# Moving the low part of the transposed-score bias into the contraction rows of a windowed-attention kernel

### What does this kernel compute?

```python
xn = _ln(x, norm1_g, norm1_b)
xs = jnp.roll(xn, (-SS, -SS), axis=(1, 2))
xw = xs.reshape(B, H//WS, WS, W//WS, WS, C).transpose(0, 1, 3, 2, 4, 5).reshape(-1, N, C)
q, k, v = split_heads(xw @ qkv_w + qkv_b)
attn = jnp.einsum('bhnd,bhmd->bhnm', q * SCALE, k)
attn = softmax(attn + rpb[None] + MASK)
out = jnp.einsum('bhnm,bhmd->bnhd', attn, v) @ proj_w + proj_b
x1 = shortcut + unshift(out)
return x1 + gelu(_ln(x1, norm2_g, norm2_b) @ fc1_w + fc1_b, approximate=False) @ fc2_w + fc2_b
```

### What was edited?

- `t_scores` no longer issues the matrix product with the low bias table. The second product of each window takes its stationary operand from a new tile `KB` in place of `KAg`. Rows 0 to 47 of `KB` are a copy of the keys of `KAg`; its rows 48 and up, and rows 100 and up of `KAg`, hold rows of the identity, written once. The matching rows of `Qh` hold the low bias, written at the first two units and again at the first two of the last strip (`EDGE` = unit 56).
- The rows 0 to 47 of `KB` are filled by one more DMA per unit, on SyncE's queue, after ScalarE has made `KAg` for that unit.
- `KAg` is written in rows 0 to 99 and the low level of the queries in rows 0 to 47 only.
- VectorE expands the low bias into two blocks at the start (four copies before step 0, four more in steps 1 to 4); the second is saved to DRAM and read back at the last strip. SyncE places these rows by DMAs in steps -3 to 1, 4 and 55 to 57.
- The scaled copy of the row maxima, `m16`, moves from VectorE (after the query blocks) to ScalarE (before the fourth exponential).
- On TensorE `scores(t, 1)` is issued before the eight transposes of `otok` and no longer after them; on VectorE the second maximum comes after the sum of the layer norm and no longer before it.

The constants come first, with their values worked out in the code: `KROWS` is 98, `LOW` 48, `ROWS` 96.

```diff
+KROWS = TROW + G
+BLR = HP * UW * N
+PLACES = ((slice(LOW, ROWS), 1, slice(0, LOW)), (slice(KROWS, FULL), 1, slice(GP, GP + FULL - KROWS)),
+          (slice(KROWS, KROWS + 16), 0, slice(GP + FULL - KROWS, GP + FULL - KROWS + 16)),
+          (slice(KROWS + 16, KROWS + 19), 0, slice(GP + FULL - KROWS + 16, AP_)),
+          (slice(KROWS + 19, KROWS + 20), 0, slice(LOW, LOW + 1)))
...
+            def place_in_q(par, rows):
+                for hp in range(HP):
+                    sp.dma_start(QAB[par][LOW + hp:ROWS:HP, 1, :, :].rearrange("p w n -> p (w n)"),
+                                 rows[hp:LOW:HP, hp * UW * N:(hp + 1) * UW * N]).then_inc(s_rowq, 16)
...
+            def second_block(u, par):
+                sp.wait_ge(s_kg[1], done(u))
+                sp.dma_start(KB[par][0:LOW, :, :, :].rearrange("p w g n -> p (w g n)"),
+                             KAg[par][0:LOW, :, :, :].rearrange("p w g n -> p (w g n)")).then_inc(s_kb[par], 16)
...
+                if isinstance(t, int) and t == 0:
+                    sp.wait_ge(s_expanded, 1)
...
+                    if not (isinstance(t, int) and t == 0):
+                        second_block(t, par)
                     wait(sp, s_pv, PAIRS * done(t - 2))
...
+                if exists(t):
+                    act.wait_ge(s_max, PAIRS // 2 * done(t))
+                    wait(act, s_mtp, done(t - 1))
+                    nc.scalar.activation(m16[:, 0:HP * UW].rearrange("p (a w) -> p a w", a=HP),
+                                         rowmax[:, :, :].rearrange("p w a -> p a w"), ACT.Copy, bias=LOGP * SB / SM,
+                                         scale=-1.0 / SM).then_inc(s_m16, 1)
                 if exists(t - 1):
                     exp(t - 1, 3)
...
+                        pe.wait_ge(s_kb[upar], 8 * (u - upar) + 16)
...
                     bias_pair(bank, bt_h, wrapped(u, late), p, True)
-                    bias_pair(bank, bt_l, wrapped(u, late), p, False)
                     for w in range(2):
                         for level in range(2):
                             i = nc.tensor.matmul(bank[:, w * COLS:(w + 1) * COLS],
-                                                 KAg[upar][:, 2 * p + w, :, :].rearrange("p g n -> p (g n)"),
+                                                 (KAg, KB)[level][upar][:, 2 * p + w, :, :].rearrange("p g n -> p (g n)"),
                                                  Qh[upar][:, level, :, 2 * p + w, :], start=False, stop=True, skip_group_check=True)
...
+                if exists(t):
+                    wait(pe, s_mT, done(t - 1))
+                    scores(t, par, 1)
                 if exists(t - 3):
...
-                if exists(t):
-                    wait(pe, s_mT, done(t - 1))
-                    scores(t, par, 1)
...
+            def expand_low(strip, part):
+                rows = low_rows[strip].rearrange("p a (i w) n -> p a i w n", i=2)
+                if part < HP:
+                    return nc.vector.tensor_copy(rows[:, part, :, 0:NWX - 1, :],
+                                                 bt_l[:, 2 * strip, part * N:(part + 1) * N].unsqueeze(1).unsqueeze(1)
+                                                 .to_broadcast([AP_, 2, NWX - 1, N]))
...
-                if exists(t):
-                    rmax(2)
                 if exists(t + 3):
                     dve.wait_ge(s_x[new], 8 * (t + 3 - new) + 16)
                     ln_sum(dve, t + 3, t + 4)
+                if exists(t):
+                    rmax(2)
...
+                if isinstance(t, int) and t == -1:
+                    dve.wait_ge(s_tables, 1)
+                    for part in range(HP):
+                        expand_low(0, part)
+                    expand_low(0, HP).then_inc(s_expanded, 1)
...
-                if exists(t):
-                    dve.wait_ge(s_max, PAIRS // 2 * done(t))
-                    nc.vector.tensor_scalar(m16[:, 0:HP * UW].rearrange("p (a w) -> p a w", a=HP),
-                                            rowmax[:, :, :].rearrange("p w a -> p a w"), -1.0 / SM, LOGP * SB / SM,
-                                            ALU.mult, ALU.add).then_inc(s_m16, 1)
```

More of the change, by code:

```diff
@@ L63 @@
 FRONT = 2
+KROWS = TROW + G
+BLR = HP * UW * N
+KB_AT = 2 * (WCOLS + WF1)
+PLACES = ((slice(LOW, ROWS), 1, slice(0, LOW)), (slice(KROWS, FULL), 1, slice(GP, GP + FULL - KROWS)),
+          (slice(KROWS, KROWS + 16), 0, slice(GP + FULL - KROWS, GP + FULL - KROWS + 16)),
+          (slice(KROWS + 16, KROWS + 19), 0, slice(GP + FULL - KROWS + 16, AP_)),
+          (slice(KROWS + 19, KROWS + 20), 0, slice(LOW, LOW + 1)))
 def exists(u):
@@ L101, in sem @@
             return ctx.enter_context(nc.semaphore(name))
-        xres = sb("xres", [PT, UNITS, CH * C], f32)
+        xres_all = sb("xres", [AP_, UNITS, CH * C], f32)
+        xres = xres_all[0:PT, :, :]
         nmean = sb("nmean", [PT, UNITS, CH], f32)
@@ L119, in swin_block_kernel @@
         xtok = sb("xtok", [PT, CH, FULL], f16)
-        hT_all = sb("hT_all", [FULL, DEEP, CH * PT], f16)
-        htok_all = sb("htok_all", [PT + 1, DEEP - 1, CH * FULL], f16)
+        hT_flat = sb("hT_all", [FULL, KB_AT + UW * FULL], f16)
+        hT_all = hT_flat[:, 0:DEEP * CH * PT].rearrange("p (d n) -> p d n", d=DEEP)
+        htok_all = sb("htok_all", [FULL, DEEP - 1, CH * FULL], f16)
         hT = [hT_all[:, i, :].rearrange("p (c n) -> p c n", n=PT) for i in range(DEEP)]
@@ L176, in swin_block_kernel @@
         s_kg = [sem(f"k_blocks_of_group{g}_ready") for g in range(G)]
+        s_kz = sem("k_groups_cleared")
+        s_kb = [sem(f"second_k_blocks_ready{i}") for i in range(2)]
+        s_expanded = sem("bias_low_expanded")
+        s_saved = sem("last_strip_bias_saved")
+        s_rowq = sem("bias_low_rows_in_q_placed")
+        s_rows = [sem(f"bias_low_rows_in_blocks_placed{i}") for i in range(2)]
+        s_ident = [sem(f"identity_rows_placed{i}") for i in range(2)]
         s_vz = sem("k_blocks_cleared")
@@ L333, in swin_block_kernel @@
         w32, wqkv = room[0:HL, 0:WCOLS], room[0:HL, WCOLS:WCOLS + WF1]
[L334 to L337, removed]
+        tables32 = htok_all[:, :, :].rearrange("p d n -> p (d n)").bitcast(f32)
+        mask32 = tables32[0:AP_, 0:4 * COLS].rearrange("p (k n) -> p k n", n=COLS)
+        rpb32 = tables32[0:AP_, 4 * COLS:6 * COLS].rearrange("p (k n) -> p k n", n=COLS)
+        w2f = tables32[:, 6 * COLS:6 * COLS + 3 * C].rearrange("p (k n) -> p k n", n=C)
         gain = sba("gain", [2 * C, 2], f32)
@@ L347, in swin_block_kernel @@
         xT = [sba(f"xT{i}", [HL, UW, GP], f16) for i in range(2)]
+        KB = [hT_flat[:, at:at + UW * FULL].rearrange("p (w g n) -> p w g n", g=G, n=GP) for at in (KB_AT, 0)]
+        low_rows = [xres_all[:, UNITS - 8 + 4 * i:UNITS - 4 + 4 * i, :].rearrange("p u c -> p (u c)").bitcast(f16)[:, 0:BLR]
+                    .rearrange("p (a w n) -> p a w n", a=HP, n=N) for i in range(2)]
+        strip_rows = nc.dram_tensor("strip_rows", (AP_, BLR), f16, kind="Internal").ap()
         QAB = [sba(f"QAB{i}", [FULL, 2, UW, N], f16) for i in range(2)]
@@ L424, in clear_blocks, with place_in_blocks, place_identity, place_constants @@
                     sp.dma_start(flat, zeros[:, 0:8 * PAIRS * HP * CP]).then_inc(s_zero, 16)
+            def place_in_q(par, rows):
+                for hp in range(HP):
+                    sp.dma_start(QAB[par][LOW + hp:ROWS:HP, 1, :, :].rearrange("p w n -> p (w n)"),
+                                 rows[hp:LOW:HP, hp * UW * N:(hp + 1) * UW * N]).then_inc(s_rowq, 16)
+            def place_in_blocks(par, rows):
+                for hp, others in ((0, slice(1, 3)), (1, slice(0, 3, 2)), (2, slice(0, 2))):
+                    src = rows[hp:LOW:HP, :].rearrange("p (a m) -> p a m", a=HP)[:, others, :]
+                    sp.dma_start(Qh[par][LOW + hp:ROWS:HP, 1, others, :, :].rearrange("p a w n -> p a (w n)"), src)\
+                      .then_inc(s_rows[par], 16)
+                for dst, level, src in PLACES[1:]:
+                    sp.dma_start(Qh[par][dst, level, :, :, :].rearrange("p a w n -> p (a w n)"), rows[src, :]).then_inc(s_rows[par], 16)
+            def place_identity(par, level):
+                for dst, at, src in PLACES:
+                    if at == level:
+                        n = dst.stop - dst.start
+                        sp.dma_start((KAg, KB)[level][par][dst, :, :, :].rearrange("p w g n -> p w (g n)"),
+                                     idt[src, :].unsqueeze(1).to_broadcast([n, UW, FULL])).then_inc(s_ident[par], 16)
+            def place_constants(par):
+                sp.dma_start(KB[par][TROW:KROWS, :, :, :].rearrange("p w g n -> p (w g n)"),
+                             KAg[par][TROW:KROWS, :, :, :].rearrange("p w g n -> p (w g n)")).then_inc(s_ident[par], 16)
+            def place_identities():
+                sp.wait_ge(s_kz, 1)
+                sp.wait_ge(s_const, NCONST)
+                for par in range(2):
+                    place_identity(par, 0)
```

(71 more changed lines are left out.)

### Where does the old version spend its time?

One profiled execution on the slowest core, in us unless ns is written; L12 is line 12 of the kernel. 1 busy time (PEld: TensorE's weight loads), 2 busy tenths in 40 slices (PEclk: granted clock), 3 DMA queues, 4 the chain that ended last, 5 costly groups with the idle time before them and its releaser, 6 DMA issues. The chain is left out here.

```text
span 993.8 us, 45261 instructions
## 1 busy us (share of the span) xinstructions
PE 939.2 (95%) x16004; PEld 753.7 (76%) x16004; DVE 892.8 (90%) x2003; ACT 764.9 (77%) x1736; POOL 781.9 (79%) x981
## 2 busy tenths in 40 slices
PE   2699999999999999999999999999999599999998
PEld 1378888888888888888888888888887356666665
DVE  7779999999999999999999999999987679999997
ACT  3488888888888888888888888888886545555554
POOL 6278888888888888888888888888886867777771
PEclk9999999999999999999999999999999669999999
DMA  5122322222222222222222222223222135555555
GB/s 194 47 72 78 79 76 67 67 73 79 74 76 67 67 73 79 74 76 67 67 73 79 74 76 67 67 74 82 73 64 52 26 81 113 119 118 117 113 117 107
DMA packets 140117, 80.61 MB, mean 81 GB/s; under 512 B 106035, under 2 KB 139092, under 8 KB 140070
## 3 DMA queue, kind: packets, MB, share of 16 engines
q1 hardware_dynamic: 139750, 79.91, 32.6%
q10 hardware_dynamic: 320, 0.07, 0.0%
HBM read 10.48 MB, written 9.63 MB: 20 GB/s over the span
## 5 line engine op out<-in xcount | busy, mean ns | idle before, releaser
L474 POOL TENSOR_TENSOR pl<-p 113x294 f16<-113x294 f32 x512 | 348.4, 692 | 51.5 <-ACT p L569 40.7
L916 DVE TENSOR_REDUCE rowmax<-banks 113x12 f32<-113x588 f32 x256 | 192.6, 752 | 45.3 <-PE banks L727 45.1
L744 PE MATMUL banks<-Qh,KAg 128*128 128x147 f16 x2048 | 217.6, 227 | 0.0
L569 ACT ACTIVATE p<-banks 113x294 f32<-113x294 f32 x512 | 207.7, 420 | 9.0 <-PE banks L744 6.2
L744 PEld LDWEIGHTS banks<-Qh,KAg 128*128 128x128 f16 x2048 | 166.2, 96 | 31.0
L760 PE MATMUL banks<-Vb,p 113*128 113x36 f16 x3072 | 183.5, 180 | 0.9 <-POOL pl L474 0.9
L760 PE MATMUL banks<-Vb,pl 113*128 113x36 f16 x1536 | 169.1, 180 | 0.0
L760 PEld LDWEIGHTS banks<-Vb,p 113*128 113x128 bf16 x3072 | 161.6, 97 | 1.1 <-POOL pl L474 1.1
L713 PE MATMUL banks<-bs_h,idt 113*128 113x294 f16 x512 | 146.6, 293 | 13.9 <-DVE mT L942 3.4
L1154 ACT ACTIVATE gel<-banks 128x448 f32<-128x448 f32 (+1 forms) x192 | 91.0, 511 | 84.9 <-PE banks L1185 84.0
L713 PE MATMUL banks<-bt_h,idt 113*128 113x294 f16 x512 | 148.2, 289 | 2.1 <-DMA Qh<-mT 1.4
(11 more groups left out here) (148 smaller groups left out, 2703.0 us busy)
## 6 DMA issues: line engine op xcount, KB each, us to landing
Qh<-QAB SPq DMA_DIRECT2D x192, 98.0 KB, 2.2
Vb<-Vn SPq DMA_DIRECT2D x256, 54.0 KB, 2.0
xres<-in_x SPq DMA_DIRECT2D x64, 147.0 KB, 2.2
KAh<-KA SPq DMA_DIRECT2D x192, 49.0 KB, 1.9
out_y<-ybuf SPq DMA_DIRECT2D x64, 147.0 KB, 2.4
Qh<-KAh SPq DMA_DIRECT2D x4, 588.0 KB, 4.9
Qh<-mT SPq DMA_DIRECT2D x128, 4.6 KB, 2.2
Vb<-KAh SPq DMA_DIRECT2D x2, 432.0 KB, 5.4
```

What stands on the lines that cost most here:

```text
L474: nc.gpsimd.tensor_tensor(pl[p % 4][:, :, :, 0:N].rearrange("p a w n -> p (a w) n"), p32[p % 4][:, :, :, 0:N].rearrange("p a w n -> p (a w ...
L569: nc.scalar.activation(p32[p % 4][:, :, :, 0:N].rearrange("p a w n -> p w a n"), src, ACT.Exp, scale=1.0 / SB).then_inc(s_exp, 1)
L744: i = nc.tensor.matmul(bank[:, w * COLS:(w + 1) * COLS], KAg[upar][:, 2 * p + w, :, :].rearrange("p g n -> p (g n)"), Qh[upar][:, level, : ...
L916: nc.vector.tensor_reduce(rowmax[:, 2 * p:2 * p + 4, :].rearrange("p (k w) a -> p k (w a)", k=2), sc[0:AP_, :, 0:2 * COLS].rearrange("p k ...
```

### What were the times without the change?

| what | us |
|---|---|
| median of 3 runs (lowest, highest) | 995.58 (993.55, 998.1) |
| profiled execution, its own time | 995.58 |
| its span in the trace | 993.8 |
| TensorE matmul busy | 939.2 (95%) |
| TensorE weight load busy | 753.7 (76%) |
| VectorE busy | 892.8 (90%) |
| ScalarE busy | 764.9 (77%) |
| GpSimd busy | 781.9 (79%) |

### What did the forecast say?

TensorE, busy 197.83 of 200 us, was taken to bound the attention phase, with VectorE as limit afterwards. From 995.6 us, minus 35 us gained there, plus 6 us for start and last strip: 967 us, range 948 to 986 us.

### What happened to the run time?

Slower: a run takes 1.9% more time than it did.

The changed kernel took 1015.11 us (median of 4 runs, 1013.66 to 1015.98) against 996.84 us for the kernel before on the same chip: a ratio of 1.0191, 95% interval 1.0173 to 1.0209. It is slower by 18 us, where 967 us had been forecast.

A forecast was written before the change was run, and what follows sets the result against it.

The forecast's parts named there:

- I allow 6 us: Start and last strip: SyncE's wait for the expanded bias and many small DMAs were expected to add 6 us.
- a period of about 10.85 us: Attention phase, steady state: time per unit falls from 11.43 to about 10.85 us, not 10.35, since some waits stay.
- put at nothing: Attention phase: the two changes of order and the added DMA per unit were counted as no gain or cost.
- the new limit: Attention phase after the change: VectorE, needing 10.35 us a unit, takes over from TensorE as what limits the period.
- The way to the other side: SyncE's queue: the new copy waits behind ScalarE's second key block, stalling 1.1 us a unit; about 1,005 us, chance slower 0.07.
- the ceiling of 1.02 us: TensorE, attention phase: eight removed products per unit at 0.13 us each are worth at most 1.02 us, 61 us in all.
- the expected gain of 0.58 us: Attention phase: 0.58 us saved per unit after waits that stay, 35 us in all.

### Why was the prediction wrong?

**The main cause.** The change saves 0.20 us a unit in the steady state, 9.8 us between units 6 and 55, and pays more than that for putting the low bias into the contraction rows: twenty transfers at the start and twenty at the last strip, issued one by one on SyncE, whose queue also carries every unit's operands. With all forty left out, and the waits for them, the same kernel took 992.8 us; with them it took 1015.1 us, so they cost 22.3 us. With only the last strip's twenty left out it took 1001.4 us, so those cost 13.7 us, and those at the start 8.6 us.

**What was right.** One product of 294 columns per pair did vanish, VectorE's copy of 0.21 us did move to ScalarE (0.25 us there), and the added copy of key rows did cost nothing in the steady state: with the copy kept and only the scaled maxima and the two orders put back, the period (the mean time from one unit's maxima to the next's) was 11.41 us, that of the old kernel with nothing but the low product removed (11.40 us). The MLP's instructions are the same; from the last unit's maxima to the end took 229.1 us before and 231.1 us after, but 229.1 us again in the run whose only edit is a shorter sum on VectorE, so this is no clear cost of the change.

**The step that failed most: "I allow 6 us" for the start and the last strip.** Measured were 11.3 us of delay by unit 6 and 15.5 us more at units 56 to 59, 26.8 us in all; less the 9.8 us won back between, that makes 17.0 of the 18 us by which the kernel became slower. The prediction named SyncE's single queue as the danger, but looked for it in the copy that recurs. It should have priced the placements by the queue: each full one holds SyncE for 0.58 us on average, twenty of them for 11.6 us at the strip, where the fourteen issues of an ordinary unit already take 8.6 of 11.26 us. Ten fall into one step, so that the queue has 13.9 us to issue there. Three idle times of TensorE at the strip, 13.6 us together, show what came of it:

- 3.07 and 5.33 us, because the most urgent entry of the queue, the two rows of the maxima, stood behind the placements. Those of unit 56 were copied by VectorE at 690.3 us and issued at 696.49. (At the place of the 3.07 us TensorE waits 1.7 us even without the placements.) The same happened at the start (5.30 us idle, unit 1's rows issued 9.2 us later than before).
- 5.20 us, because the changed TensorE program waits at the end of step 57 until unit 57's placements have landed, ahead of products that do not read them. They were issued up to 711.36 us and TensorE went on at 713.60. Had this wait stood at the first product that reads the rows, part of the 5.20 us might have been spared; no run moved it alone.

After the second and third TensorE ran at about half clock (0.50 and 0.56 granted), an estimated 2.5 and 2.2 us of full-clock time in the two stretches of 5 us; that is more than the 3.0 us still missing from the 16.6 us by which these four steps exceed the period, so not all of it can have cost time.

The same twenty transfers with one small row each held the queue 5.9 us in place of 11.6, and the kernel took 1006.6 us: loss and issuing time fell together, about 1 us for 1 us (0.9 with the small rows, 1.2 with the full ones, by the medians). Of the first two waits it can be said that the late entry had not yet been issued, so there the queue's time is what held it. How much of a placement's time on the queue depends on its bytes or its rows is open: a run that keeps the bytes and takes away only the issues was not made.

As to issuing, the Trainium skill, page "Perfetto Trace Analysis", section "What 'DMA-bound' means", says that the time on an issuing engine's sequencer track is descriptor generation and not the moving of data, and lists it as a limit of its own. The timeline agrees as far as it goes: from 684 to 696 us the queue was issuing nearly all the time while the DMA engines were busy for a share of 0.40, hardly more than the 0.38 of an ordinary stretch.

With all placements left out, 4.3 us of delay by unit 6 remain. About 3 us of them come at unit 1, where the rows of the maxima wait in the same queue behind identity rows and constants of the new key block (2.63 us). The 6 us would have covered these; it had nothing in it for forty placements.

**The second step that failed: "a period of about 10.85 us".** It was 11.26 us. The sum took TensorE as the limit because it was busy 197.83 of 200 us, and then took the next busiest engine as the new one. Neither was the limit. With only the low product removed from the old kernel, 1.02 us of TensorE's time per unit, the period fell by 0.06 us and the kernel from 996.6 to 992.0 us. The busy share had misled: a matrix product of 294 columns stands in the trace with 0.29 us though the next one starts after 0.13 us, so each can hide up to 0.16 us of idle time behind it, and a TensorE that waits a little and often looks full. With the product gone TensorE still showed 190.92 of 200 us busy. That hand-offs between the engines set the period is read from the waits: in the old order VectorE and TensorE passed two banks of scores back and forth (VectorE waited 16.7 us for scores in 300 us, and 18.5 us with the product gone). The prediction had seen this wait and took 0.44 of the 1.02 us off for what stays of it and others; 0.96 us went when only the product was removed. The new orders and the moved copy, of which the orders had been put at nothing, took this wait away (1.2 us) and gained 0.15 us together (which of them, no run parted), and waits came up elsewhere: 9.3 us before the key block, 5.6 of them behind ScalarE.

**VectorE was not "the new limit" by its total work either.** Shortening one of its operations by 0.23 us a unit left the period at 11.26 us and the time at 1014.2 us; VectorE waited 0.23 us longer for ScalarE's half of the normalised input. The timeline shows a turn through both engines, 5.3 us on VectorE and 5.8 us on ScalarE. That this turn alone holds the period is not shown: no run shortened ScalarE's part.

**The way to the other side** was forecast as a stall at every unit and 1,005 us. The queue was the right one and the direction too, but no unit in the steady state stalls on it (its steps alternate between 11.22 and 11.30 us); the cost is in a few steps. The sum of that rival does not fit the forecast either: a stall of 1.1 us eats the ceiling of 1.02 us, but set against the expected gain of 0.58 us it would leave about 1,033 us.

### What carries over to other kernels?

Price one-time work by the queue it is issued on and by what stands behind it: count the transfers, take their issuing time from the timeline, and compare it with what the queue has left in one period (here 2.7 us, against 5.3 us for ten placements). In this kernel two short, urgent rows behind ten bulky ones stopped TensorE for 5.33 us. Put a wait for such work where its result is first read. Before a gain is booked on the busiest engine, look for engines that wait for each other in turn; where both sides showed waits here, removing 1.02 us of work from one gave 0.06 us. And look at the granted clock behind every long idle time of TensorE: part of the price can stand there.

### What did the runs show of the hardware that was not expected?

- Issuing a transfer on SyncE took 0.27 us for one row of 64 bytes (three in 0.81 us) and 0.63 to 0.79 us for 16 rows of two pieces of 1,568 bytes (three in 1.88 and in 2.37 us). It did not follow the bytes: a row of maxima with 4.6 KB held the queue 0.59 us, and the copy of the key rows with 192 KB held it 0.59 us too. Twenty full placements held the queue for 11.6 us. The Trainium skill, page "DMA: Bandwidth & Descriptors", section "Anatomy of one DMA — SWDGE (gpsimd) path", says of transfers issued by GpSimd that descriptor generation is a small part of their fixed cost and that most of it is the receipt of the last write; no run here issued these from GpSimd, and on SyncE it was the issuing that filled up the queue.
- After idle times of 5.33 and 5.20 us TensorE came back at 1.2 GHz: in 699 to 705 and in 713 to 719 us the granted clock was 0.50. After 3.07 us of idle time it stayed at full clock (1.00 in 683 to 687 us), while in the run with the small transfers it was 0.58 in 681 to 684 us, behind an idle time of only 1.67 us. What decides between the two is open here.
- TensorE at 98.9% busy (197.83 of 200 us) gave back 0.06 of the 1.02 us of work per unit that was taken from it.
